# Gating and normalising the output in one VectorE pass in a gated delta rule, with the square sums moved on TensorE

## The edit

The multiply of `gate` by `o`, which GpSimd did in place for each group, is gone. VectorE now computes y from `o`, `o_rn` and `gate` in one scalar_tensor_tensor for each head (16 of 128x128 with `o_rn` as the scalar for each partition) instead of four tensor_tensor of 128x512. On VectorE the two halves of this work stand one convolution apart in the order: conv 0, half 0, conv 1, half 1, conv 2, conv 3, instead of conv 0, conv 1, half 0, conv 2, half 1, conv 3. On TensorE the square sums of chunk n+1 stand behind the transposes of k and the four gate projections instead of ahead of them.

```diff
@@ TensorE
                 def body(n, b, c, j, s, follows, more):
-                    if follows:
-                        square_sums(n + 1)
                     turn_k(n, j)
                     for i in range(4):
                         project_gate(n, j, i)
+                    if follows:
+                        square_sums(n + 1)
                     query_products(n, j)
                     state_products(n, j)
                     solve(n)
@@ VectorE
                 def gated(n, i):
                     w(orn_s.now(n, i))
                     for gi in (2 * i, 2 * i + 1):
-                        w(og_s.now(n, gi))
-                        dve.tensor_tensor(heads(y, gi), heads(gate, gi), heads(o_rn, gi).unsqueeze(2).to_broadcast([P, HG, DV]), ALU.mult).then_inc(y_s.sem, 1)
+                        for k in range(HG):
+                            h = HG * gi + k
+                            ins = dve.scalar_tensor_tensor(y[:, h], o[:, h], o_rn[:, h:h + 1], gate[:, h], ALU.mult, ALU.mult)
+                        ins.then_inc(y_s.sem, 1)
@@
                     rms(n, j)
                     if more:
                         conv(n + 2, j, 0)
-                        conv(n + 2, j, 1)
                     gated(n, 0)
                     if more:
-                        conv(n + 2, j, 2)
+                        conv(n + 2, j, 1)
                     gated(n, 1)
                     if more:
+                        conv(n + 2, j, 2)
                         conv(n + 2, j, 3)
                     if follows:
                         key_scores(n + 1)
@@ GpSimd
-                    for gi in range(G):
-                        w(o_s.now(n, gi)); w(gate_out.now(n, gi))
-                        pool.tensor_tensor(heads(gate, gi), heads(gate, gi), heads(o, gi), ALU.mult).then_inc(og_s.sem, 1)
                     root(n)
                     if follows:
                         masked_decays(n + 1)
```

More of the change, by code:

```diff
@@ L308, in gated_delta @@
         s_mm, Sd_s, S_s = sig("s_mm", G), sig("S_decayed", G), sig("S", G, primed=True)
-        osq_s, oss_s, orn_s, og_s, y_s = sig("o_sq", G), sig("o_ss", 2), sig("o_rn", 2), sig("o_gated", G), sig("y", G)
+        osq_s, oss_s, orn_s, y_s = sig("o_sq", G), sig("o_ss", 2), sig("o_rn", 2), sig("y", G)
         yt_mm, yT_s = sig("y_turned", G, primed=True), sig("yT", G)
```

## The program it belongs to

```python
def step(S, inp):
    q_t, k_t, v_t, g_t, b_t = inp
    S = S * jnp.exp(g_t)[..., None, None]
    mem = jnp.einsum('bhk,bhkv->bhv', k_t, S)
    delta = (v_t - mem) * b_t[..., None]
    S = S + jnp.einsum('bhk,bhv->bhkv', k_t, delta)
    o_t = jnp.einsum('bhk,bhkv->bhv', q_t * scale, S)
    return (S, o_t)
...
```

## Baseline

| what | value |
| --- | --- |
| time, median of 3 runs | 5486.21 us (5483.83 to 5489.3) |
| the profiled execution | 5483.83 us, span 5481.7 us |
| the gated-delta stage | about the first 2750 us of the span |
| PE busy, 1000 to 1500 us | 481.27 of 500 us |
| VectorE busy, same stretch | 343.93 of 500 us |
| ScalarE and GpSimd busy, same stretch | 241.89 and 206.65 of 500 us |
| granted TensorE clock, same stretch | 0.97 |
| `gated` (L901), 128x512, 128 times | 144.2 us, mean 1167 ns; min 680, median 692, max 1758 ns |
| GpSimd gate times o (L1026), 128x512, 128 times | 159.5 us, mean 1279 ns |
| GpSimd decay times mask (L987), 128x512, 128 times | 186.6 us, mean 1489 ns; min 1254 ns |
| one `conv` on VectorE (L796, three 128x256) | 1.52 us |
| sixteen scalar_tensor_tensor 128x128 with one PSUM input (L821) | 4.21 us |

### Its profile

How to read it: one execution, slowest core, us unless ns; L and a number is a source line. 1 busy time by engine, 2 the same in 40 slices (tenths; PEclk the granted TensorE clock), 3 DMA queues, 4 the chain that set the end, 5 groups by cost and what they waited for, 6 DMA issues and landing times. The chain is left out here.

```text
span 5481.7 us, 104905 instructions
## 1 busy us (share of the span) xinstructions
PE 4876.4 (89%) x36890; PEld 3543.3 (65%) x36890; DVE 3819.4 (70%) x9111; ACT 2743.2 (50%) x6711; POOL 2285.4 (42%) x1860
## 2 busy tenths in 40 slices
PE   5999999999999999999889989984488788998998
PEld 3787777777777777777766546641156665664665
DVE  5766667667667666667578668746699647875874
ACT  2444544545544544544468658724400116874882
POOL 2434434434434434434267447514422115743761
PEclk7999999999999999999999999987699758999998
DMA  2000000000000000000000000000000000000000
GB/s 85 6 9 9 6 10 7 7 9 7 7 9 9 6 9 7 7 9 7 11 25 0 24 5 0 0 7 0 8 1 1 1 1 30 0 24 5 0 0 16
DMA packets 170085, 52.60 MB, mean 10 GB/s; under 512 B 142304, under 2 KB 166112, under 8 KB 168928
## 3 DMA queue, kind: packets, MB, share of 16 engines
q1 hardware_dynamic: 168160, 44.30, 3.7%
q10 hardware_dynamic: 1536, 3.21, 0.2%
HBM read 36.99 MB, written 10.49 MB: 9 GB/s over the span
## 5 line engine op out<-in xcount | busy, mean ns | idle before, releaser
L796 DVE SCALAR_TENSOR_TENSOR gd_qkT<-gd_ps,gd_w_qk,gd_qkT 128x256 f32<-128x256 f32 x768 | 365.3, 482 | 164.3 <-ACT gd_qkT L630 143.6
L981 POOL TENSOR_TENSOR gd_gV<-gd_g,cst 128x512 f32<-128x512 f32 x128 | 130.3, 1040 | 836.8 <-PE gd_ps L510 836.8
L417 PE MATMUL gd_ps<-gd_taps,gd_xwins 128*128 128x512 f32 x1024 | 464.9, 597 | 0.0
L1537 ACT ACTIVATE L_ffn_s<-L_ffn_s,L_ffn_nb,L_ffn_r 128x128 f32<-128x128 f32 x1024 | 419.4, 482 | 3.1
L674 ACT ACTIVATE gd_X<-gd_ps 128x512 f32<-128x512 f32 x384 | 201.6, 636 | 431.8 <-PE gd_ps L496 431.7
L1357 POOL TENSOR_TENSOR L_ffn_t<-L_ffn_t 128x512 f32<-128x512 f32 x128 | 190.2, 1486 | 396.2 <-DVE L_ffn_t L1578 396.2
L417 PEld LDWEIGHTS gd_ps<-gd_taps,gd_xwins 128*128 128x128 f32 x1024 | 193.5, 192 | 191.5 <-issue 185.3
L857 DVE SCALAR_TENSOR_TENSOR gd_v<-gd_ps,gd_n_ec,gd_v 128x128 f32<-128x128 f32 x512 | 135.3, 343 | 210.6 <-PE gd_ps L474 140.3
L1576 DVE TENSOR_TENSOR L_ffn_t<-L_ffn_ps,L_ffn_sb_rope 128x512 f32<-128x512 f32 x256 | 176.8, 691 | 101.8 <-PE L_ffn_ps L1382 101.8
L865 DVE TENSOR_TENSOR gd_Z<-gd_ps,cst 128x256 f32<-128x256 f32 x384 | 162.8, 424 | 112.3 <-PE gd_ps L512 93.8
L521 PE MATMUL gd_ps<-gd_Z,gd_X 128*128 128x64 f32 x2048 | 239.1, 275 | 0.0
(11 more groups left out here) (389 smaller groups left out, 13677.7 us busy)
## 6 DMA issues: line engine op xcount, KB each, us to landing
L_ffn_sb_rope<-in_rope SPq DMA_DIRECT2D x4, 2048.0 KB, 8.3
gd_tap_row<-in_L_attn_conv_v SPq DMA_DIRECT2D x2, 2048.0 KB, 15.8
gd_blocks<-gd_nA SPq DMA_DIRECT2D x256, 16.0 KB, 1.7
gd_Z<-gd_blocks SPq DMA_DIRECT2D x32, 128.0 KB, 2.0
gd_inverses<-gd_Z SPq DMA_DIRECT2D x32, 128.0 KB, 1.7
gd_gV<-gd_inverses SPq DMA_DIRECT2D x256, 16.0 KB, 1.9
L_ffn_sb_wqkv<-in_L_ffn_wqkv SPq DMA_DIRECT2D x4, 768.0 KB, 9.3
out<-out_tok SPq DMA_DIRECT2D x8, 256.0 KB, 2.6
```

Source lines behind the costliest of these rows:

```text
L417: ins = pe.matmul(ps[4 + i % 2][:], xwin(j)[:, t:t + P], taps[:, t, 512 * i:512 * (i + 1)], start=(t == 0), stop=(t == TAPS - 1))
L796: ins = dve.scalar_tensor_tensor(produced(j, i), ps[6 + i % 2][:, P + t:P + t + WIDE], w_tap[:, at, t:t + 1], produced(j, i), ALU.mult, AL ...
L1537: ins = act.activation(s[b][:, i, k], s[b][:, i, k], ACT.Exp, scale=r[b][:, h:h + 1], bias=nb[b][:, i, k:k + 1])
```

## Timing with the edit

Change in run time: +2.4%.

The kernel with the change took 5616.33 us (median of four runs, 5603.23 to 5631.98), against 5487.3 us for the kernel before: ratio 1.0238, 95% interval 1.0209 to 1.0265. It is slower by 129 us, on a forecast of +150 us. The profiled execution took 5599.27 us, with a span of 5597.3 us.

The account below looks back on a forecast made before the run. PE, nearly always busy, was taken to wait for VectorE in the changed stretch, with the solve's transposes next; likeliest 4.7 us a chunk (6 in full) times 32 gave +150 us: 5635 us, 8 times in 10 between 5510 and 5690.

Parts of the forecast that it names:

- Direction and cause: Gated-delta stage: slower, chance 0.79, as VectorE's added instructions take turns with GpSimd's; dropping GpSimd's four multiplies releases little.
- the term: VectorE's gating, per chunk: 4 + 5 + 1.5 - 4.6 = 6 us in full, 1 to 3 if partial, likeliest 4.7.
- A microsecond of VectorE as a microsecond of the chunk: Between first convolutions and the projection awaiting a PSUM bank, each microsecond added to VectorE lengthens each of 32 chunks equally.
- The square sums: Moved behind gate projections, they hide about 0.9 us of PE waits; most turns into the wait for the inverse's DMA.
- The other side: VectorE's sixteen short instructions cost 4.0 us instead of 4.6, hidden PE waits become time: 5455 us; faster, chance 0.13.

## Afterwards

### Why the prediction was right, and where its sizes were off

**Direction and cause: right.** The prediction said that GpSimd's multiplies stood in idle time, that VectorE between the first convolutions and TensorE's projections sets the length of a chunk, and that sixteen short instructions there would take turns with GpSimd's decay products. The main cause of the 129 us is this: in this kernel a VectorE instruction that reads two tensors in SBUF did not run while a GpSimd instruction that reads SBUF was at work, and with both engines queued they alternated, one instruction each. The time that VectorE lost came back as PE's wait for convolutions, 63.5 us before and 166.9 us after. The eight instructions of the first half took 6.36 us beside four GpSimd products, 2.15 us when one input came from PSUM; with that one input changed the whole kernel fell from 5616 to 5483 us, level with the 5488 us before the change. Changing the gating alone cost 121 us; moving the square sums alone gained 15 us (to 5472 us).

The Trainium skill, "SBUF — State Buffer", section "SBUF: two separate sides", says that the port pair shared by VectorE and GpSimd is an exclusive lock held for the whole instruction, taken by a VectorE instruction with two SBUF inputs only against a GpSimd instruction that reads SBUF. The trace agrees: two of VectorE's took 2.63 us beside two decay products of 2.59 us, and with the input from PSUM the half beside the same products took 2.15 us.

**The size of the term: too large in full, close as chosen, and that in part by luck.** It forecast 6 us more on VectorE a chunk if all turns were lost, 1 to 3 if only part were, and named 4.7 us as likeliest without working it out. Measured: 9.6 - 4.6 = 5.0 us, with all turns lost. By parts: sixteen instructions alone 4.3 us (4 forecast); four turns in the first half 6.36 - 2.15 = 4.2 us (up to 5 forecast: in a turn of 1.3 us the short instruction's own 0.26 us are not lost, and the sum counted them a second time); the second half, beside the scaling of v, 3.23 - 2.15 = 1.1 us (1 to 2 forecast).

**A microsecond of VectorE as a microsecond of the chunk: this step was too simple.** The 5.0 us became 3.9 us a chunk (82.0 to 86.0). So +150 us was forecast and +129 us came (interval +115 to +145 us). With the gating changed alone, VectorE's gating grew by 156 us and PE's waits for convolutions by 123 us. Where the remaining fifth is given back I have not traced to one place. The forecast had no clock in it. In one chunk, behind PE's new waits of 2.10 and 1.89 us the granted clock of the next 5.3 us was 0.68, and a projection of v took 5.29 us instead of 3.60. Over the whole stage this hardly counts: all projections of v together grew from 464.9 to 485.5 us, others of PE's groups shrank, and PE's busy time, from its busy share between 1000 and 1500 us, was 78.9 us a chunk before and 78.7 us after. Where the clock falls may matter more: with the convolutions in their old order VectorE was 1.5 us a chunk quicker, the transposes of y ran at a granted clock of 0.54, and the time was no shorter (5622 us).

**The square sums: direction right, share too pessimistic, and a side effect missed.** It forecast that of 0.9 us of hidden waits most would turn into the wait for the inverse's DMA. Alone, the move gained 15 us, about 0.5 us a chunk, and that DMA wait rose from 13.6 to 30.8 us in all: about half was kept. Not forecast: the tiny matmuls of the square sums are followed by a stretch of low clock in both places where they stood. Beside the changed gating the gain did not show (5616 us with both, 5609 us with the gating alone, intervals overlapping).

**The other side** (short instructions keep their turn and lose nothing, 5455 us) did not happen: they lost about 5 us of turns a chunk.

### What to carry to other kernels

Before work goes from GpSimd to VectorE, look at what GpSimd does beside the new place, not at how much it is relieved: each VectorE instruction with two SBUF inputs can be held for one whole GpSimd instruction. Here eight short ones next to four GpSimd products lost 4.2 us on 2.15 us of work, where the two long ones that they replace had lost 2.0 us. One input left in PSUM removed the loss. A place where GpSimd is idle or only writes should do the same, going by the instructions there that ran at 0.26 us each; no run put the whole gating in such a place. Fewer and larger instructions lose fewer turns, but still lose some. And when TensorE's waits move, check the granted clock behind them: the reordering that gathered them into one piece of 4.86 us gained nothing.

### What the runs showed of the hardware

**Alternation of the two engines.** With both queued, the order in the chunk looked at was one of VectorE's, one of GpSimd's, and the short side paid: 0.26 us instructions took 1.3 us each, GpSimd's went from 1.26 only to 1.3 us. The two engines' first instructions began 0.02 us apart, VectorE's ahead (1043.79 and 1043.81), and it was VectorE's that was held (1.44 us). In the kernel before, with instructions of 0.69 us on VectorE, GpSimd's were stretched to a mean of 1.49 us. A memset on GpSimd, which only writes, held nobody: the last three instructions of the first half, at 0.86 us together, ran beside it at full speed.

**A low clock behind the square sums.** The square sums are 32 matmuls of two columns. PE is busy all through them, and the granted clock falls soon after. Kernel before, stretches over the square sums and over the gate projections; between them lie 1.07 us of transposes of k at clock 1.00 (columns: stretch, length, busy us of PE, PEld, DVE, ACT, POOL, granted clock, DMA share, GB/s):

```profile
1118.00:1121.30 3.30, 3.30 (x32) 3.30 (x31) 2.85 (x14) 0.00 (x0) 0.00 (x0) 1.00 0.01 2
...
1122.60:1128.00 5.40, 5.39 (x8) 1.91 (x8) 2.10 (x7) 2.24 (x4) 2.38 (x4) 0.68 0.13 30
```

Kernel with the change, stretches over the square sums, the query products and the state products:

```profile
1080.00:1083.60 3.60, 3.60 (x33) 3.54 (x31) 1.93 (x10) 0.60 (x1) 0.00 (x0) 1.00 0.11 36
1083.60:1086.10 2.50, 2.50 (x33) 2.48 (x34) 0.55 (x2) 1.29 (x6) 2.10 (x1) 0.74 0.24 26
1086.10:1089.10 3.00, 2.99 (x36) 2.79 (x32) 0.93 (x4) 2.95 (x12) 3.00 (x1) 0.65 0.27 24
```

The low clock moved with the sums: the gate projections fell from 5.42 to 3.80 us, and the query and state products rose from 2.06 + 1.95 to 2.77 + 2.92 us. Moving the sums alone, with the gating as before, did the same (gate projections 164.2 to 128.7 us, query products 66.0 to 102.1 us in all). That the sums cause it is read from these two moves; no run left them out.
